# Query/key projections of an adaLN block: the input's low half from GpSimd to VectorE, its rounding from VectorE to ScalarE, gate tiles later in the stream

### What is the reference?

```python
mod = (silu(c) @ w_mod).reshape(B, 6, 1, -1)          # sa, ca, ga, sb, cb, gb
ga, gb = (2*(g >= 0) - 1) * maximum(abs(g), 0.25)     # for both gates
h = layernorm(x) * (1 + ca) + sa
q, k, v = split(h @ w_qkv.T + b_qkv)                  # 8 heads of 64, S = 512, D = 1024
attn = softmax(where(causal, k q^T, -10000))
x = x + ga * (attn v @ w_o.T + b_o)
h = layernorm(x) * (1 + cb) + sb
x = x + gb * ((silu(h @ W_gate.T) * (h @ W_up.T)) @ W_down.T)      # F = 2752
```

### What does the change do?

VectorE normalises input tiles 0, 2 and 3 and ScalarE tile 1, in two halves of the columns; before, they had two tiles each, whole. In a chunk ScalarE evacuates the transposed input from PSUM twice, to `h_tmp` and rounded to `ht_h`, and VectorE makes `ht_l` in place of the rounding copy; GpSimd keeps only the weights' low halves. ScalarE rounds the weights of chunk 0 after the normalisation, not before it. VectorE waits for chunk k's evacuation before it begins the modulation of chunk k+1, as before. In the stream a chunk's weight tile comes behind its two modulation tiles, and the three gate tiles that were loaded and reduced with chunks 5 to 7 come after the value weights; `mods(n)` reduces the next n tiles of the stream's order, so all later calls reduce tiles that lie three further back, and the last call, ahead of `mod2_ready`, takes what is left (four instead of one).

```diff
-XN_ACT = (1, 3)
+XN_ACT = (1,)
...
-GA_EARLY = 3
...
-    STREAM += [("w", _k), ("mod", (CA, _k)), ("mod", (SA, _k))]
-    if _k >= DK - GA_EARLY:
-        STREAM.append(("mod", (GA, _k - DK + GA_EARLY)))
+    STREAM += [("mod", (CA, _k)), ("mod", (SA, _k)), ("w", _k)]
 STREAM += [("w", V0 + n) for n in range(N_V)]
-STREAM += [("mod", (GA, k)) for k in range(GA_EARLY, DK)]
+STREAM += [("mod", (GA, k)) for k in range(DK)]
...
# GpSimd
-            for k in range(DK):
-                weight_lo(k)
-                pool.wait_ge(h_hi, k + 1)
-                G.tensor_tensor(ht_l[:, k, :], h_tmp[:, k % 2, :], ht_h[:, k, :].bitcast(F32), ALU.subtract
-                                ).then_inc(h_lo, 1)
-            for n in range(V0, O0):
+            for n in range(O0):
                 weight_lo(n)
...
# ScalarE
-            weight_hi(0)
-            for t in XN_ACT:
-                act.wait_ge(xn_shift, 1)
-                A(xn[:, t, :], x_sb[:, t, :], ACT.Identity, bias=rt[:, t:t + 1], scale=rs[:, 1, t:t + 1]
-                  ).then_inc(xn_by_act, 1)
+            act.wait_ge(xn_shift, 1)
+            for half in range(2):
+                for t in XN_ACT:
+                    c = slice(512 * half, 512 * half + 512)
+                    A(xn[:, t, c], x_sb[:, t, c], ACT.Identity, bias=rt[:, t:t + 1], scale=rs[:, 1, t:t + 1]
+                      ).then_inc(xn_by_act, 1)
             for k in range(DK):
-                if k:
-                    weight_hi(k)
+                weight_hi(k)
                 act.wait_ge(ht_full, k + 1)
                 act.wait_ge(mod1_ready, k + 1)
                 if k >= 2:
                     act.wait_ge(h_lo, k - 1)
                 A(h_tmp[:, k % 2, :], ps[:, 6 + k % 2, :], ACT.Identity, bias=mod_c[:, SA, k:k + 1],
+                  scale=mod_c[:, CA, k:k + 1])
+                A(ht_h[:, k, :], ps[:, 6 + k % 2, :], ACT.Identity, bias=mod_c[:, SA, k:k + 1],
                   scale=mod_c[:, CA, k:k + 1]).then_inc(ht_evac, 1)
...
# VectorE
-            for t in range(TT):
-                if t not in XN_ACT:
-                    V.tensor_scalar(xn[:, t, :], x_sb[:, t, :], mv[:, t, 0:1], rs[:, 1, t:t + 1], ALU.subtract, ALU.mult
-                                    ).then_inc(xn_ready, 1)
+            for half in range(2):
+                for t in range(TT):
+                    if t not in XN_ACT:
+                        c = slice(512 * half, 512 * half + 512)
+                        V.tensor_scalar(xn[:, t, c], x_sb[:, t, c], mv[:, t, 0:1], rs[:, 1, t:t + 1], ALU.subtract,
+                                        ALU.mult).then_inc(xn_ready, 1)
...
-            mod1(0)
             for k in range(DK):
+                mod1(k)
                 dve.wait_ge(ht_evac, k + 1)
-                V.tensor_copy(ht_h[:, k, :], h_tmp[:, k % 2, :]).then_inc(h_hi, 1)
-                if k + 1 < DK:
-                    mod1(k + 1)
-                    if k + 1 >= DK - GA_EARLY:
-                        mods(1)
+                V.tensor_tensor(ht_l[:, k, :], h_tmp[:, k % 2, :], ht_h[:, k, :].bitcast(F32), ALU.subtract
+                                ).then_inc(h_lo, 1)
```

More of the change, by code:

```diff
@@ L108, in lo_on_pool, with lo_count @@
     return n < MLP0 + EARLY_MLP
+def lo_count(n):
+    return n + 1 if lo_on_pool(n) else n - MLP0 - EARLY_MLP + 1
 def block_program(nc, x_in, c_in, key_pos, q_pos, w_mod, w_qk, w_v, w_o, w_mlp, b_qk, b_v, b_o, out):
@@ L209, in block_program @@
         w_hi, lo_pool, lo_dve, w_used = sem("w_hi"), sem("lo_pool"), sem("lo_dve"), sem("w_used")
-        xn_shift, xn_by_act, xn_ready, ht_full, ht_evac, h_hi, h_lo = sem("xn_shift"), sem("xn_by_act"), sem("xn_ready"), sem("ht_full"), sem("ht_evac"), sem("h_hi"), sem("h_lo")
+        xn_shift, xn_by_act, xn_ready, ht_full, ht_evac, h_lo = sem("xn_shift"), sem("xn_by_act"), sem("xn_ready"), sem("ht_full"), sem("ht_evac"), sem("h_lo")
         q_hi, q_lo, k_hi, k_lo = sem("q_hi"), sem("q_lo"), sem("k_hi"), sem("k_lo")
@@ L242, in wait_split @@
         def wait_split(engine, n):
[L244 to L247, removed]
+            engine.wait_ge(lo_pool if lo_on_pool(n) else lo_dve, lo_count(n))
         def tile_done(engine, item):
@@ L570, in modulate, with weight_lo @@
                                        accum_out=mod_c[:, j, k:k + 1]).then_inc(mod_read, 1)
+            def weight_lo(n):
+                hi, lo = split_of(n)
+                dve.wait_ge(w_hi, n + 1)
+                V.tensor_tensor(lo, slot(("w", n)), hi.bitcast(F32), ALU.subtract).then_inc(lo_dve, 1)
             def bound_gate(j, ready):
@@ L743, in _ @@
             mlp_input(1)
[L745 to L748, removed]
             def ahead(i, n):
@@ L802, in input_transpose @@
                     pe.wait_ge(ht_evac, k - 1)
+                if k % 4 == 0:
+                    half = k // 4
+                    pe.wait_ge(xn_by_act, len(XN_ACT) * (half + 1))
+                    pe.wait_ge(xn_ready, (TT - len(XN_ACT)) * (half + 1))
                 for t in range(TT):
-                    if k == 0:
-                        by, order = (xn_by_act, XN_ACT) if t in XN_ACT else (xn_ready, [u for u in range(TT) if u not in XN_ACT])
-                        pe.wait_ge(by, order.index(t) + 1)
                     last = transpose(ps[:, 6 + k % 2, P * t:P * t + P], xn[:, t, P * k:P * k + P], ident[:])
```

### What does the profiler show before the change?

How to read it: one execution, slowest core, us unless ns; L and a number is a source line. 1 busy time by engine, 2 the same in 40 slices (tenths; PEclk the granted TensorE clock), 3 DMA queues, 4 the chain that set the end, 5 groups by cost and what they waited for, 6 DMA issues and landing times.

```text
span 369.4 us, 4656 instructions; the slowest of 8 cores (363.3 to 369.4 us)
## 1 busy us (share of the span) xinstructions
PE 323.6 (88%) x1660; PEld 271.3 (73%) x1660; DVE 268.8 (73%) x437; ACT 162.6 (44%) x300; POOL 108.4 (29%) x60
## 2 busy tenths in 40 slices
PE   4039887898789979995999999999999999999994
PEld 1028775666667879664998888888888888888883
DVE  3787899649995998689767777777865666666525
ACT  2143231463544973602366544455445455544420
POOL 0239978892920494584100000000000000000002
PEclk9999998999969995687699999999999999999999
DMA  7999989994395055593129878778975556610002
GB/s 182 311 332 286 288 271 263 312 304 155 114 249 208 0 172 197 177 318 114 51 62 291 249 254 229 243 259 250 240 262 170 170 176 197 198 57 0 2 0 114
DMA packets 20330, 71.35 MB, mean 193 GB/s; under 512 B 2642, under 2 KB 2642, under 8 KB 20308
## 3 DMA queue, kind: packets, MB, share of 16 engines
q1 hardware_dynamic: 20308, 71.07, 61.8%
HBM read 70.01 MB, written 1.05 MB: 192 GB/s over the span
## 4 chain that ended last, share of the span: by engine, by line
PE 63%; DVE 23%; DVEq 4%; issue 3%; DMA 2%; ACT 2%; POOL 2%; SPq 0%; ACTq 0%
PE ps L1007 20%; DVE raw L569 11%; PE ps L1008 10%; PE ps L796 8%; PE ps L797 7%; PE ps L798 7%; PE ps L1020 3%; DMA x_sb<-x_in 2%; POOL ht_l L328 2%; DVE x_sb L706 1%; DVE ht_h L616 1%; PE ps L1022 1%; DVE pt_l L661 1%; PE ps L910 1%; PE ps L909 1%
## 5 line engine op out<-in xcount | busy, mean ns | idle before, releaser
L1007 PE MATMUL ps<-h,mlp_w 128*128 128x512 f32 x312 | 110.9, 398 | 0.0
L1008 PE MATMUL ps<-h,mlp_w 128*128 128x256 f32 x312 | 87.6, 281 | 0.0
L748 DVE TENSOR_TENSOR mlp_w<-raw,mlp_w 128x1024 fp32r<-128x1024 f32 x60 | 73.4, 1223 | 14.9 <-ACT mlp_w L376 14.8
L569 DVE SCALAR_TENSOR_TENSOR raw<-raw,s_row 128x1024 f32<-128x1024 f32 x43 | 73.4, 1731 | 0.0
L1007 PEld LDWEIGHTS ps<-h,mlp_w 128*128 128x128 f32 x312 | 58.6, 188 | 14.3
L376 ACT CAST mlp_w<-raw 128x1024 fp32r<-128x1024 f32 x65 | 67.6, 1047 | 0.0
L1008 PEld LDWEIGHTS ps<-h,mlp_w 128*128 128x128 f32 x312 | 58.9, 189 | 0.7
L360 POOL TENSOR_TENSOR y_sb<-y_sb,x_sb 128x512 f32<-128x512 f32 x2 | 2.6, 1280 | 178.6 <-DVE y_sb L786 178.6
L304 POOL TENSOR_TENSOR aw_l<-raw,aw_h 128x1024 fp32r<-128x1024 f32 x16 | 46.3, 2900 | 14.1 <-ACT aw_h L376 14.1
L796 PE MATMUL ps<-ht_h,aw_h 128*128 128x256 f32 (+1 forms) x64 | 24.6, 385 | 10.9 <-POOL ht_l L328 10.9
L796 PE MATMUL ps<-mlp_w,a_h 128*128 128x512 f32 x84 | 33.0, 393 | 0.0
(11 more groups left out here) (150 smaller groups left out, 620.7 us busy)
## 6 DMA issues: line engine op xcount, KB each, us to landing
raw<-w_mlp SPq DMA_DIRECT2D x65, 512.0 KB, 5.0
raw<-w_mod SPq DMA_DIRECT2D x48, 512.0 KB, 6.5
raw<-w_qk SPq DMA_DIRECT2D x8, 512.0 KB, 11.0
x_sb<-x_in SPq DMA_DIRECT2D x4, 512.0 KB, 7.7
raw<-w_v SPq DMA_DIRECT2D x4, 512.0 KB, 8.3
raw<-w_o SPq DMA_DIRECT2D x4, 512.0 KB, 7.2
y_out<-y_sb SPq DMA_DIRECT2D x4, 256.0 KB, 2.2
ga_row<-key_pos SPq DMA_DIRECT2D x1, 256.0 KB, 10.6
```

The costliest lines, as they stand in the source:

```text
L569: V.scalar_tensor_tensor(out=t, in0=t, scalar=1.0, in1=s_row[:], op0=ALU.mult, op1=ALU.mult, accum_out=mod_c[:, j, k:k + 1]).then_inc(mod_ ...
L748: V.tensor_tensor(lo, slot(("w", n)), hi.bitcast(F32), ALU.subtract).then_inc(lo_dve, 1)
L1007: mm(ps[:, bank, :], wh[:, c], h2[:, k].rearrange("p s a t -> p (s a t)"), start=k == 0, stop=False)
L1008: last = mm(pair_half(ps[:, bank, :], 0), wl[:, c], h2[:, k, :, 0, :], start=False, stop=k == DK - 1)
```

### How fast was the old version?

| | |
|---|---|
| median of 2 runs | 377.21 us (376.82 to 377.6) |
| the profiled execution's own time | 371.23 us |
| its span, slowest core | 369.4 us (cores 363.3 to 369.4) |
| TensorE / weight loads busy | 323.6 us (88%) / 271.3 us (73%) |
| VectorE busy | 268.8 us (73%), 437 instructions |
| ScalarE busy | 162.6 us (44%) |
| GpSimd busy | 108.4 us (29%), 60 instructions |
| moved from memory | 70.01 MB |

### What was expected?

The prediction took the input projections to be bound by VectorE and GpSimd taking turns; +7 us there, +3.4 at attention's end and about 1.5 taken back were summed to +9 us: 386 us, 8 in 10 between 378 and 391.5.

### Did it help?

Run time went up by 4.5%.

The changed kernel took 390.04 us (median of 11 runs, 386.35 to 395.86) against 376.72 us for the kernel before (median of 10 runs): a ratio of 1.0448, 95% interval 1.0365 to 1.0531. The profiled executions took 386.39 and 371.23 us.

A forecast was written before the change was run, and what follows sets the result against it.

The forecast's parts named there:

- The chunk of the projections: Input projections: GpSimd's weight subtraction runs between VectorE's two modulations, so a chunk takes about 7.0 us, for all seven repeats.
- The projections' end: End of the input projections: +7 us, the last low half starting later but taking 0.7 us less.
- The first low half of the input: Start of the projections: 1.7 us later, as VectorE normalises three tiles and the first weight subtraction falls among its modulations.
- the seven repeats: Projection chunks from first low half to last: about 7.0 us each, 49 us, where before took 44.8.
- the last low half: Last chunk of the projections: forecast to start at 77.1 us, where it started at 69.3 before.
- The gates at the end of attention: End of attention: three gate reductions return on a chain through VectorE's modulations, 3 x 1.14 = +3.4 us.
- What was taken back: Ahead of attention's end: about 1.5 us less, as GpSimd is nearer done with value weights when VectorE's reductions begin.
- way to the other side: Projections: subtraction slips beside ScalarE's evacuation, chunk 5.9 us, projections end 1 us earlier, kernel 379 us; no separate chance given.

### Why was the prediction right about the direction and wrong about the size?

The forecast was slower, 386 us from 377.2, a change of 2.3%, with a range that ended at 3.8%. Measured was 4.5% (3.7 to 5.3%), and the profiled executions differ by 15 us, not 9. The main cause is the handover in the projections' chunks, about 8 us: GpSimd's turn falls between VectorE's two modulations, 7.01 us a chunk for 5.92. With the gate tiles reduced where they were before, and the rest as changed, the kernel took 378.7 and 379.2 us against 370.3 and 371.0. The gates' later place is the second cause: alone it made 378.3 and 380.9 us of the same 370.3 and 371.0. By the mean span of the eight cores in the profiled executions the first adds 8.4 us, the second 5.6 and both together 14.7. The forecast had sized the first, and its terms for the second came to about nothing: +3.4 us at the end of attention, -1.5 ahead of it, and some 3.4 less in chunks 5 to 7, which its +7 for the projections contains.

That the changed kernel's profiled execution took 386.39 us, the very number of the forecast, is luck. The forecast added its 9 us to 377.2, but the trace from which it took its terms was of an execution of 371.23 us; from there the same sum gives 380.

**The chunk of the projections: right.** The forecast was that a chunk would take about 7.0 us, because GpSimd's weight subtraction would fall between VectorE's two modulations and no longer beside anything that VectorE waits for. It took 7.01 us, with the second modulation at 3.42 us for 1.22. The kernel before took 5.92 us (7.05 with a gate tile). That this order of turns is the cause was shown by a kernel with the same work, in which ScalarE rounded the weights a chunk further ahead and GpSimd's subtraction was held until VectorE waits for ScalarE's evacuations: chunks of 5.6 to 5.8 us, and 376.7 us for the kernel where the changed one takes 386.4 in its profiled run. These 9.7 us are more than the 8 above, as such a chunk is also shorter than the 5.92 us of the kernel before.

The Trainium skill, in "SBUF — State Buffer", section "Who interferes with whom", says that a VectorE instruction with two SBUF inputs contends with a GpSimd instruction that reads SBUF, and that the one that comes second waits for the whole instruction. The traces agree: the modulation reads two tiles and took 1.22, 2.27 or 3.42 us by how much of GpSimd's work lay ahead of it.

**The projections' end: the terms right, their sum too large.** Forecast +7 us; measured +2.7 to +6.7 on the eight cores, 5.3 in the mean. The terms came true. The first low half of the input was forecast 1.7 us later and came 1.6 later in the mean (0.6 to 2.9), and the seven repeats from there to the last took 49.1 us, forecast 49. But 24.5 + 1.7 + 49 is 75.2 us, not the 77.1 at which the forecast put the last low half; on core 0 it began at 74.8. Added rightly, the terms give about +5 us, and the whole forecast would have come out some 2 us lower, further from what was measured. From the end of the last low half to the first query evacuation a core takes 5.6 us at a granted clock of 1.00, or 7.2 at 0.76, in both kernels: before, two of the eight cores took 7.2, among them the slowest; of the changed kernel two others did.

**The gates at the end of attention: the mechanism right, the term mis-sized.** This is the step that failed. The three reductions that come back there were priced at 1.14 us each, +3.4 us. They cost +10.1 us (13.5 us for the stretch, 3.4 before), since each took 3.43 us behind a GpSimd subtraction of an MLP tile. The price of an uncontended reduction was used in a stretch where GpSimd runs four subtractions in a row; the turns, which the forecast had worked out for the projections, were not applied here. With the three reductions moved ahead of the transposed values, before those subtractions begin, the stretch took 3.4 us again and the kernel 377.7 and 378.9 us.

**The output weights: missing from the sum.** Reductions free the stream's slots, and the order of the tiles says which. The first output tile waits for VectorE's 25th modulation. Three reductions fewer in the projections push the 25th from before the first head into head 4, the tile is issued at 126.0 us and no longer at 101.5, and ScalarE stands for 9.0 and 6.1 us at the rounding of these weights with the softmax of the next heads behind it. With the output tiles two places further ahead in the stream the waits were gone, attention was 8.5 us shorter in the mean of the cores (12 on the slowest), and the kernel took 377.8 us, in a single execution.

**What was taken back: too little.** The forecast gave 1.5 us for fewer collisions with GpSimd's value weights in early attention. What came back there was 6.4 us in the mean of the cores, 8.4 on core 0: from the first query evacuation to the evacuation of the second head's values they take 41.3 us, before 47.7. With the gates late and nothing else changed it is 41.8, with the gates back in the chunks 48.2, so this is the gates' place and not the handover. On core 0 two parts can be seen. GpSimd's multiplications now wait 12.6 us for their own tiles, and so miss VectorE's four reductions in a row: these took 1.22 us each, where before two of them took 3.4, so 4.4 us came back. And TensorE no longer pauses behind them: before, it was busy for 0.6 of 3.5 us, and the granted clock of the next 9 us was 0.52 (half speed, 1.2 GHz); now it stayed at 1.00. One product of the values took 0.43 us there before and 0.23 now, by which some 4 us of these 9 came back, an estimate.

After attention another 2.9 us came back, as GpSimd is done with its tiles when the residual is added. Chunks 5 to 7, shorter by a modulation each, gave 3.4 us (7.05 against 5.92 us each), which the forecast had counted. So 10 us at the end of attention and 8 to 9 in its middle came to no more than 5.6 us in the mean of the cores, and 7 to 10 in the kernel's time.

The forecast's way to the other side, a subtraction that slips beside the evacuation at 5.9 us a chunk and 379 us, did not come by itself; made to happen, it gave chunks of 5.6 to 5.8 us and 376.7 us.

### What carries over to other kernels?

Plan two engines that take turns as one: place each turn of the less critical one where the critical one waits for a third engine, and price an instruction by who stands ahead of it in that stretch. When work is moved along a ring of buffers, count which consumer frees the slot of each later tile; moving three reductions by half a kernel delayed tiles that they have nothing to do with. A wait that appears in the trace can hide a gain of the same size, so look at each stretch with the wait removed. And add measured differences to the time of the execution that they were read from.

### What did the runs show of the hardware?

Small VectorE instructions wait as well as large ones: a 128x8 step with one tile as its input, `mod_c`, took 2.20 us beside GpSimd's MLP subtractions, where another such 128x8 step (`gate_sgn`) took 0.17 in the kernel before with GpSimd idle, and the two mask steps went from 0.61 to 4.86 us when they fell among the value weights.

When both engines have work waiting, the turn goes back and forth by instruction: in the changed kernel's end of attention three modulations in a row took 3.43 us each, one GpSimd subtraction ahead of every one, and never two.

A pause of TensorE showed in its clock afterwards: on core 0 of the kernel before it was busy for 0.6 us of the 3.5 up to 102.0 us, and the next 9 us had a granted clock of 0.52, with all 9 us busy and 26 matmuls recorded; the changed kernel, busy throughout, had 1.00 and 44 there. By the chain that ended last, the pause was a wait for VectorE, whose modulations GpSimd had held up twice.
